# Rotation, stacking and score maxima of a transformer block: work handed to GpSimd, transfers to every second row, maxima ahead of a small network

## What was changed

VectorE's low halves of the weights of v and o go to GpSimd, which scales the staged weights in place and then subtracts the high half. Three of the four cosine products, those of pairs 1 to 3, go to GpSimd too, in two halves each, and alternate between two buffers. A stacking transfer writes rows c, c+2, ..., c+30 of a block of 32 rows instead of 16 rows in succession. The first two maxima steps stand ahead of the first layer of the network `t2`, on TensorE and VectorE. In one activation of ScalarE, the function Copy becomes Identity.

```diff
-AFTER_QK = [("v", 0, 0), ("v", 0, 1), ("t2", 0), ("max", 0, 0), ("max", 0, 1), ("max", 1, 0), ("v", 1, 0), ...
+AFTER_QK = [("v", 0, 0), ("v", 0, 1), ("max", 0, 0), ("max", 0, 1), ("t2", 0), ("max", 1, 0), ("v", 1, 0), ...
...
+        q_cosined_odd = sb("q_cosined_odd", [P, 2, S])
+        cosined = [q_cosined_even, q_cosined_odd]
...
-                            at = block_row * HD + c * (HD // 2)
-                            sp.dma_start(dst[at:at + HD // 2, r * HP:(r + 1) * HP, :], qhl[:, n % 2, c, part, :]).then_inc(stacked[n], 16)
+                            at = block_row * HD + c
+                            sp.dma_start(dst[at:at + HD - 1:2, r * HP:(r + 1) * HP, :], qhl[:, n % 2, c, part, :]).then_inc(stacked[n], 16)
...
+            def vo_low(m):
+                pool.wait_ge(w_hi, W_ORDER.index(m) + 1)
+                for k in range(KT):
+                    src = stage_qkvo[m][:, k * D:(k + 1) * D]
+                    nc.gpsimd.tensor_scalar(src, src, W_SCALE, None, ALU.mult).then_inc(vo_scaled, 1)
+                    pool.wait_ge(vo_scaled, KT * (m - 2) + k + 1)
+                    nc.gpsimd.tensor_tensor(wqkvo[:, m, 1, k, :], src, wqkvo[:, m, 0, k, :], ALU.subtract).then_inc(vo_lo, 1)
+
+            def cosine_product(n):
+                for c in range(2):
+                    pool.wait_ge(*ring_read("proj", *PAIRS_KQ[n], c))
+                if n >= 2:
+                    pool.wait_ge(q_sum, 2 * (n - 1))
+                for c in range(2):
+                    nc.gpsimd.tensor_tensor(cosined[n % 2][:, c, :], qb[:, n % 2, c, :], rope[:, 0, :], ALU.mult).then_inc(q_cos_pool, 1)
+
+            vo_low(2)
+            pool.wait_ge(rope_in, 16)
+            for n in range(1, len(PAIRS_KQ)):
+                cosine_product(n)
+            vo_low(3)
...
                 if n >= 2 and c == 0:
                     act.wait_ge(q_sin, n - 1)
+                    if n == 2:
+                        act.wait_ge(q_cos, 1)
+                    else:
+                        act.wait_ge(q_cos_pool, 2)
...
-                nc.scalar.activation(ux[:, 0, k, :], x2T[:, k, :], ACT.Copy, scale=y[:, 1, k:k + 1]).then_inc(ux_hi, 1)
+                nc.scalar.activation(ux[:, 0, k, :], x2T[:, k, :], ACT.Identity, scale=y[:, 1, k:k + 1]).then_inc(ux_hi, 1)
...
-                nc.vector.tensor_tensor(q_cosined, qb[:, s, :, :], rope[:, 0:1, :].to_broadcast([P, 2, S]), ALU.mult).then_inc(q_cos, 1)
+                if n == 0:
+                    nc.vector.tensor_tensor(cosined[0], qb[:, s, :, :], rope[:, 0:1, :].to_broadcast([P, 2, S]), ALU.mult).then_inc(q_cos, 1)
...
-                    nc.vector.tensor_tensor(q_rot[:, c, :], q_cosined[:, c, :], q_sined[:, 1 - c, :], ALU.add).then_inc(q_sum, 1)
+                    nc.vector.tensor_tensor(q_rot[:, c, :], cosined[n % 2][:, c, :], q_sined[:, 1 - c, :], ALU.add).then_inc(q_sum, 1)
...
-            low(2, range(KT))
...
-                low(3, ((0, 1), (2,), (), ())[n])
             rotated_low(3)
-            low(3, (3,))
```

More of the change, by code:

```diff
@@ L81, in after_step @@
     return [("mt", g) for g in MT_STEP if MT_STEP[g] == h]
-AFTER_QK = [("v", 0, 0), ("v", 0, 1), ("t2", 0), ("max", 0, 0), ("max", 0, 1), ("max", 1, 0), ("v", 1, 0), ("max", 1, 1), ("v", 1, 1),
+AFTER_QK = [("v", 0, 0), ("v", 0, 1), ("max", 0, 0), ("max", 0, 1), ("t2", 0), ("max", 1, 0), ("v", 1, 0), ("max", 1, 1), ("v", 1, 1),
             ("max", 2, 0), ("max", 2, 1), ("t2", 1), ("max", 3, 0), ("v", 2, 0), ("max", 3, 1), ("v", 2, 1), ("max", 4, 0), ("t2", 2),
@@ L193, in block_kernel @@
         hT = sb("hT", [P, 2, 3, S], F16)
-        q_cosined = hT[:, :, :, :].rearrange("p i f s -> p (i f s)")[:, 0:4 * S].bitcast(F32).rearrange("p (c s) -> p c s", c=2)
+        q_cosined_odd = sb("q_cosined_odd", [P, 2, S])
+        q_cosined_even = hT[:, :, :, :].rearrange("p i f s -> p (i f s)")[:, 0:4 * S].bitcast(F32).rearrange("p (c s) -> p c s", c=2)
+        cosined = [q_cosined_even, q_cosined_odd]
         q_sined = x2T[:, 0:2, :]
@@ L250, in block_kernel @@
         normed, nx_y, nx_hi, nx_lo = sem("normed"), sem("nx_y"), sem("nx_hi"), sem("nx_lo")
-        w_hi, w_lo = sem("w_hi"), sem("w_lo")
+        w_hi, w_lo, vo_scaled, vo_lo = sem("w_hi"), sem("w_lo"), sem("vo_scaled"), sem("vo_lo")
+        q_cos_pool = sem("q_cos_pool")
         ring_filled, ring_free = sems("ring_filled", 2), sems("ring_free", 2)
@@ L341, in _ @@
             maxima(1)
-            sp.wait_ge(w_lo, 3 * KT)
+            sp.wait_ge(vo_lo, KT)
             load_group(3)
@@ L493, in project_v @@
                 ps, filled = ring_turn("v", t)
-                pe.wait_ge(w_lo, 3 * KT)
+                pe.wait_ge(vo_lo, KT)
                 mm = split_product(ps[:, :], lambda p, k: nx[:, p, k, t * P:(t + 1) * P], lambda q, k: wqkvo[:, 2, q, k, :],
@@ L543, in project_output @@
                 pe.wait_ge(ot_lo, k + 1)
-                pe.wait_ge(w_lo, 4 * KT)
+                pe.wait_ge(vo_lo, 2 * KT)
                 if k == 0:
@@ L770, in maxima_row @@
                 nc.scalar.copy(mrow[96:128, g % 2, :], ring[k][:, :].bitcast(F16)[96:128, 0:S]).then_inc(ring_free[k], 1)
-            for kind, n, *part in AFTER_QK[3:]:
+            for kind, n, *part in AFTER_QK[2:]:
                 if kind == "v" and part == [1]:
@@ L776, in _ @@
                     maxima_row(n)
-                elif kind == "t2":
+                elif kind == "t2" and n:
                     t2_part(n)
@@ L1041, in rotation_products @@
                     dve.wait_ge(q_sum, 2 * n)
-                nc.vector.tensor_tensor(q_cosined, qb[:, s, :, :], rope[:, 0:1, :].to_broadcast([P, 2, S]), ALU.mult).then_inc(q_cos, 1)
+                if n == 0:
+                    nc.vector.tensor_tensor(cosined[0], qb[:, s, :, :], rope[:, 0:1, :].to_broadcast([P, 2, S]), ALU.mult).then_inc(q_cos, 1)
                 nc.vector.tensor_tensor(q_sined[:, :, :], qb[:, s, :, :], rope[:, 1:3, :], ALU.mult).then_inc(q_sin, 1)
             def rotate(n):
-                dve.wait_ge(q_cos, n + 1)
                 dve.wait_ge(q_sin, n + 1)
@@ L1050, in rotate @@
                     if n:
+                        dve.wait_ge(q_cos_pool, 2 * n + c - 1)
+                    else:
+                        dve.wait_ge(q_cos, 1)
+                    if n:
                         dve.wait_ge(q_hi, 2 * (n - 1) + c + 1)
                         dve.wait_ge(q_lo, 2 * (n - 1) + c + 1)
-                    nc.vector.tensor_tensor(q_rot[:, c, :], q_cosined[:, c, :], q_sined[:, 1 - c, :], ALU.add).then_inc(q_sum, 1)
+                    nc.vector.tensor_tensor(q_rot[:, c, :], cosined[n % 2][:, c, :], q_sined[:, 1 - c, :], ALU.add).then_inc(q_sum, 1)
             def rotated_low(n):
@@ L1075, in _ @@
                 rotate(n)
-                low(3, ((0, 1), (2,), (), ())[n])
             rotated_low(3)
-            low(3, (3,))
[L1080 to L1085, removed]
+            for use in AFTER_QK:
                 if use[0] == "max":
@@ L1088, in _ @@
                         head_max(use[1], t)
-                    if use == ("max", 0, 0):
+                    if use == ("max", 1, 0):
                         silu(1)
+                elif use == ("t2", 0):
+                    k, before = RING[("t2", 0)]
+                    dve.wait_ge(ring_filled[k], before + 1)
+                    nc.vector.tensor_tensor(z[:, 1, :], ring[k][:, 0:KT], vec("t2_b1"), ALU.add).then_inc(z_set, 1)
+                    dve.wait_ge(z_set, 2)
+                    dve.sem_inc(ring_free[k], 1)
             def turn_sums(i):
```

## The program it belongs to

```python
xn = _rmsnorm(x, rms_weight) * (1.0 + scale) + shift          # scale, shift: a quantised layer on the condition
nx = _ada_rmsnorm(x, time_emb, w_norm1, t1_w1, t1_b1, t1_w2, t1_b2)
q = (nx @ wq + bq).reshape(b, s, N_HEADS, HEAD_DIM)            # 16 heads of 32, s = 512, D = 512
k = (nx @ wk + bk).reshape(b, s, N_HEADS, HEAD_DIM)
v = (nx @ wv + bv).reshape(b, s, N_HEADS, HEAD_DIM)
q = q * c + _rotate_half(q) * si
k = k * c + _rotate_half(k) * si
probs = softmax(einsum('bshd,bthd->bhst', q, k) / sqrt(32))
attn = einsum('bhst,bthd->bshd', probs, v).reshape(b, s, D_MODEL)
x = x + attn @ wo + bo
nx = _ada_rmsnorm(x, time_emb, w_norm2, t2_w1, t2_b1, t2_w2, t2_b2)   # t2: silu(time_emb @ w1 + b1) @ w2 + b2
return x + (gelu(nx @ w_gate) * (nx @ w_up)) @ w_down
```

## Where the time went without the edit

| | |
|---|---|
| Median of 3 runs | 309.19 us (308.95 to 309.86) |
| Profiled execution | 312.42 us, span of its slowest core 310.6 us |
| TensorE busy | 276.2 us, 89% of the span |
| VectorE busy | 181.3 us, 58% |
| ScalarE busy | 142.5 us, 46% |
| GpSimd busy | 11.5 us, 4% |
| Chain that ended last | TensorE 69%, VectorE 12%, DMA 7%, ScalarE 6% |

### Its profile

The page is one execution under the profiler, slowest core; times in us unless marked ns, Lnnn a source line. Parts: engine busy times, 40 slices in busy tenths (PEclk is TensorE's granted clock), DMA queues, the critical chain, the costliest instruction groups (busy, mean ns, idle before and its releaser), DMA issues.

```text
span 310.6 us, 3805 instructions; the slowest of 8 cores (306.1 to 310.6 us)
## 1 busy us (share of the span) xinstructions
PE 276.2 (89%) x1420; PEld 134.7 (43%) x1420; DVE 181.3 (58%) x284; ACT 142.5 (46%) x225; POOL 11.5 (4%) x26
## 2 busy tenths in 40 slices
PE   0269959999999998999998997799999999999995
PEld 0169943446445443232323452344444444444442
DVE  0284978897999578762447967953343434341113
ACT  1523847533416466679876516552333333331110
POOL 0002010000000002020100010000000000000000
PEclk9999999998799999999999997999999999999999
DMA  6999979099920150005805050384000000000003
GB/s 112 324 339 321 346 266 267 23 126 118 119 35 12 30 191 0 19 0 151 273 1 203 2 203 0 127 281 179 26 1 0 0 2 0 0 2 0 0 0 135
DMA packets 8272, 32.86 MB, mean 106 GB/s; under 512 B 1184, under 2 KB 4896, under 8 KB 6176
## 3 DMA queue, kind: packets, MB, share of 16 engines
q1 hardware_dynamic: 8256, 32.64, 38.4%
HBM read 27.92 MB, written 1.05 MB: 93 GB/s over the span
## 4 chain that ended last, share of the span: by engine, by line
PE 69%; DVE 12%; DMA 7%; ACT 6%; issue 3%; SPq 2%; POOL 0%; ACTq 0%; DVEq 0%; POOLq 0%
PE ring L416 18%; PE pair L648 13%; PE pair L416 10%; PE ring L538 9%; DVE mx L1065 4%; DMA mods_w<-in_t 4%; PE pair L424 3%; PE pair L508 3%; PE pair L506 3%; DMA attn_area<-qhl 2%; PE pair L606 2%; PE ring L606 2%; PE pair L457 2%; PE pair L548 2%; SPq L303 1%
## 5 line engine op out<-in xcount | busy, mean ns | idle before, releaser
L648 PE MATMUL pair<-hT,attn_area 128*128 128x512 f16 x192 | 43.8, 380 | 1.1 <-DVE hT L1228 1.1
L1065 DVE TENSOR_REDUCE mx<-pair 128x1 f32<-128x512 f32 x64 | 39.3, 684 | 7.5 <-PE pair L506 7.2
L416 PE MATMUL pair<-nx,attn_area 128*128 128x512 f16 x168 | 40.2, 396 | 3.2 <-DVE nx L1011 3.2
L416 PE MATMUL ring<-nx,attn_area 128*128 128x512 f16 x168 | 37.4, 379 | 0.0
L784 ACT ACTIVATE probs<-pair 128x512 f32<-128x512 f32 x64 | 33.1, 604 | 2.7 <-PE pair L508 2.5
L538 PE MATMUL ring<-probs,v 128*64 128x512 f32 x128 | 31.0, 604 | 2.1 <-ACT osb L791 2.0
L648 PEld LDWEIGHTS pair<-hT,attn_area 128*128 128x128 f16 x192 | 18.7, 98 | 24.0 <-issue 1.6
L416 PEld LDWEIGHTS pair<-nx,attn_area 128*128 128x128 f16 x168 | 16.7, 101 | 25.3 <-DVE nx L1011 4.8
L416 PE MATMUL ring<-nx,wqkvo 128*128 128x512 f16 x96 | 23.9, 415 | 3.3 <-DVE nx L1009 3.1
L865 ACT CAST hT<-qb 128x512 f16<-128x512 f32 x16 | 9.9, 619 | 35.1 <-DVE qb L1220 31.8
L416 PEld LDWEIGHTS ring<-nx,attn_area 128*128 128x128 f16 x168 | 16.4, 98 | 19.8
(11 more groups left out here) (140 smaller groups left out, 343.6 us busy)
## 6 DMA issues: line engine op xcount, KB each, us to landing
mods_w<-in_gud SPq DMA_DIRECT2D x4, 1536.0 KB, 9.1
mods_w<-in_t SPq DMA_DIRECT2D x1, 3072.0 KB, 14.2
attn_area<-qhl SPq DMA_DIRECT2D x24, 128.0 KB, 7.2
stage<-in_gud SPq DMA_DIRECT2D x2, 1536.0 KB, 8.2
probs<-in_gud SPq DMA_DIRECT2D x2, 1536.0 KB, 7.8
probs<-in_w_proj SPq DMA_DIRECT2D x4, 512.0 KB, 10.3
mods_w<-in_t SPq DMA_DIRECT2D x1, 2048.0 KB, 19.4
attn_area<-in_wqkvo SPq DMA_DIRECT2D x2, 1024.0 KB, 22.8
```

The costliest lines, as they stand in the source:

```text
L416: mm = nc.tensor.matmul(ps, lhs(p, k), rhs(q, k), start=(k == 0 and p + q == 0), stop=(k == KT - 1 and (p, q) == PARTS[-1]))
L648: mm = nc.tensor.matmul(bank[m], wdn[:, f // GF % 4, p, f % GF, m * P:(m + 1) * P], hT[:, q, f % 3, :], start=(f == 0 and p + q == 0), sto ...
L1065: nc.vector.tensor_reduce(mx[:, h, t:t + 1], bank[n], AX_X, ALU.max).then_inc(bank_free[n], 1)
```

## On the chip

New time over old: 1.0196, so slower.

The changed kernel takes 316.06 us (median of 6 runs, 315.28 to 317.15) against 309.68 us (308.95 to 310.09): the ratio is 1.0196, 95% interval 1.0176 to 1.0216, some 6 us slower. The profiled execution's slowest core has a span of 314.0 us, against 310.6. The spans differ by less than the times because the profiled execution of the kernel before, 312.42 us, was slower than all six timed ones; so the two profiles are compared by their stages.

What follows compares the result with a forecast made beforehand. The prediction took VectorE and TensorE both to limit from 80 us, TensorE being unable to gain as much as VectorE. It counted 1.1 us for idle time and 1.0 for the clock, 2.1 us less: 307.1 us, range 304.8 to 315.0.

Steps and rivals of the forecast that it cites:

- The step that failed: Rotation stage, 50 to 96 us: with some 8.5 us off its queue, VectorE could begin maxima at about 75 us instead of 79.
- The duration it took for GpSimd: Work moved to GpSimd: a product of 128x512 takes 1.27 us, so a cosine product, two of them, takes 2.5 us.
- The low halves of v's weights: On GpSimd: eight operations, at most 10 us, ending about when the first cosine product is wanted.
- The rival: From 52 us GpSimd's 18 us and VectorE's 16 run in turn; maxima near 86 us, about 315 us; four chances in ten.
- The other statement of the Trainium skill: GpSimd and VectorE contending in SBUF: the second to issue waits for the first to finish; cited for the rival.
- Full queues at 114 GB/s: Stacking transfers: the queues were fully busy at only 114 GB/s while these transfers ran.
- the landing: Stacking transfers before TensorE's maxima: twice the rows halve the 7.68 us, so data is there at 72.3 us instead of 76.1.
- The gain in time: Whole kernel: 2.1 us less, from TensorE's idle time and its half clock.
- TensorE's idle time: From 69 to 96 us TensorE idles only 1.1 us, all counted as gain.
- its clock: TensorE's half clock of 76.2 to 80 us costs up to 1.9 us more; 1.0 us counted as gain.

## Looking back

### Why the prediction was wrong

**The main cause.** While GpSimd read SBUF, VectorE's operations with two SBUF operands were held up, and the change put GpSimd's reads beside VectorE's rotation work, which sets when the score maxima can begin. GpSimd was busy with them for 28.7 us from 50 to 80 us (10.67 + 7.18 + 7.12 + 3.72). VectorE gave away 8.5 us of work, but the rotation work that it kept, 16.5 us in the kernel before, took 12.2 us more. The first maximum came 4.1 us later in the stage and the stage ended 6.1 us later on the slowest core (5.0 and 5.5 on the median core), and the kernel took 316.06 us instead of 309.68. This was shown apart from any dependence: with GpSimd doing operations of the same kinds, sizes and places on a tile that nobody uses, the old kernel took 327.71 us, and with 28.6 us of fills in their place, which read nothing, 311.09 us.

**The step that failed** is the one that let GpSimd's operations run beside VectorE's at their undisturbed durations, and so had VectorE at its maxima by 75 us instead of 79, four microseconds earlier. They began 4.1 us later in the stage. The duration it took for GpSimd, 1.27 us for 128x512, was of an operation beside which VectorE only read PSUM. The low halves of v's weights, put at 10 us at most, took 13.3 us (48.90 to 62.15): a scaling is 1.49 us even alone, and 2.08 on average here. VectorE waited 2.4 us for the product behind them. Worse, VectorE's sine product went from 1.22 to 1.69 us on average and a rotated low half from 0.69 to 1.14.

**The rival was right** in its mechanism, and in part by luck in its time. The prediction gave the exclusion of the two engines four chances in ten, with maxima 7 us later (86 us instead of 79) and a time of about 315 us; measured were maxima 4.1 us later and 316.06 us, 1 us outside the range. The engines did not run fully in turn, as the rival had it: 28.7 us of GpSimd's work cost VectorE 12.2. The time still came out longer, with two more microseconds that the slowest core lost behind its first maximum. There TensorE's granted clock was 0.82 from 80 to 96 us instead of 0.95, and six matmuls of v's projection took 2.61 us at 94 us, where they took 1.46 before. On core 3 of the same execution the clock was 0.99 in that stretch, and it lost 0.3 us there; TensorE had stood idle for 1.7 us between 61 and 69 us on both cores, so that does not tell them apart, and what lowered the clock is not shown.

The Trainium skill, SBUF — State Buffer, "Who interferes with whom", states that a VectorE instruction with two SBUF inputs contends with a GpSimd instruction that reads SBUF and not with one that only writes it. The runs with reads and with fills agree, 1.0575 against 1.0046. The other statement of the Trainium skill that the prediction cites, that the second to issue waits for the first to finish, fits a VectorE product that began just behind GpSimd's multiplication (2.29 us instead of 1.22) and not one that began behind its scaling (1.62 us, though the scaling had 1.43 still to run); there the measurement decides.

Exclusion should have been the forecast. The trace before held no large example, and that absence was priced at four chances in ten. It held one small hint: at 38.48 us an operation of GpSimd with two operands of 128x4 from SBUF took 1.38 us beside VectorE operations of two SBUF operands, where the other two of its kind took 1.01 and 1.04; VectorE's kept their 0.68.

**The transfers were read rightly, and their gain was put too low.** Full queues at 114 GB/s were taken as a limit that twice the rows would lift, and the landing was forecast to halve. Its median fell from 7.2 to 2.4 us, a third. In the changed kernel TensorE's first maxima began 28.6 us into the stage (71.98), 2.5 earlier than before, where 3.8 were forecast, since the transfers had to wait for VectorE's late rotation. With the transfers and the order changed alone they began 4.9 us earlier. The Trainium skill, SBUF — State Buffer, "Door 1: The DMA port swizzle (why [64,N] ≈ [32,N])", gives the port of a partition by its number: sixteen rows in succession lie behind four ports, every second row of 32 behind eight. With the page's 435 GB/s for sixteen ports that makes, as an estimate, 109 and 218 GB/s; the traces show about 114 with the rows in succession, with other transfers in it, and some 200 with every second row, so they agree.

**The gain in time was over-estimated.** 2.1 us were counted, 1.1 for TensorE's idle time and 1.0 for its clock. With the transfers and the order changed alone the kernel took 309.0 us, ratio 0.9969 (0.9948 to 0.9989), 1.0 us less. TensorE's idle time between 69 and 96 us went, as counted, but its half clock did not. It was counted as the 3.8 us from 76.2 to 80 us; with the stretches on either side, of clock 0.91 and 0.95, it was 6.7 us before, and it was 6.8 in that run. The small network's 32 one-column matmuls, which then stood behind the first maxima, took 5.00 us instead of 3.87.

**By parts:** transfers and order give 0.3%; the cosine products on GpSimd alone beside them turn this into a loss of 0.5%; the low halves alone into one of 1.8%; both together 2.0%. These are times of the slowest core.

### What to carry to other kernels

An idle engine isn't free room. Before work is moved to GpSimd, look at what VectorE does in the same stretch; if its operations take two operands from SBUF, count a good part of GpSimd's reading time as VectorE's own: here 28.7 us of it cost VectorE 12.2 us, more than the 8.5 that were taken off it. A stretch in which VectorE reads PSUM is a better place for such work: there GpSimd's operations ran at their own 1.27 and 1.49 us, and VectorE's maxima kept their 0.68. A transfer that fills the queues at a rate far under that of others is worth a look at which rows it writes, and a gain that frees TensorE from one wait is only worth what its granted clock leaves of it. And a stage is best compared on all cores: the slowest one here lost 2.0 us behind its first maximum, the median core 0.3.

### What the runs showed of the hardware that was not expected

- GpSimd's scaling of 128x512 with one operand from SBUF takes 1.49 us undisturbed, longer than the multiplication of two operands, 1.27 us.
- The two kinds of operation cost VectorE differently. A product of 1.22 us that met the multiplication took 2.29 us, 1.07 more, until that multiplication of 1.31 us was done; the one behind it, which met the scaling, took 1.62 us, 0.40 more.
- Fills by GpSimd left VectorE's operations with two SBUF operands as they were (688 and 1222 ns, against 688 and 1224 before), but one scaling by VectorE of 128x4 took 0.91 us beside them instead of 0.16.
